# Expert rows weighted on ScalarE and added by accumulating scatters

**Trace summary.** The page is one execution under the profiler, slowest core; times in us unless marked ns, Lnnn a source line. Parts: engine busy times, 40 slices in busy tenths (PEclk is TensorE's granted clock), DMA queues, the critical chain, the costliest instruction groups (busy, mean ns, idle before and its releaser), DMA issues. The chain is left out here.

```text
span 1129.0 us, 14790 instructions
## 1 busy us (share of the span) xinstructions
PE 828.1 (73%) x3636; PEld 530.9 (47%) x3636; DVE 706.4 (63%) x1899; ACT 494.7 (44%) x1198; POOL 558.7 (49%) x591
## 2 busy tenths in 40 slices
PE   4699357776777878767777675799967159999950
PEld 2366234443444444444444433344454148888840
DVE  7666448787787887878878788822265932222226
ACT  0233666565665656656566511121143024444410
POOL 2011677777777777777777504000000037777730
PEclk9899559899988898998889896999978569999985
DMA  5011754344333344344343300260011012322338
GB/s 170 14 48 48 189 178 108 109 108 110 107 108 109 108 109 108 107 110 110 107 110 109 87 0 1 88 222 0 1 50 67 0 47 94 94 94 94 94 120 267
DMA packets 66873, 107.36 MB, mean 95 GB/s; under 512 B 16473, under 2 KB 49262, under 8 KB 66798
## 3 DMA queue, kind: packets, MB, share of 16 engines
q0 software_dynamic: 25728, 71.99, 22.7%
q1 hardware_dynamic: 41070, 34.50, 9.6%
HBM read 88.73 MB, written 17.72 MB: 94 GB/s over the span
## 5 line engine op out<-in xcount | busy, mean ns | idle before, releaser
L600 POOL DMA_INDIRECT steps_rows<-node_table,plan_step_srcI x416 | 396.8, 954 | 135.5 <-issue 114.2
L970 PE MATMUL steps_psHome<-steps_rows,steps_hotHome 128*128 128x272 f32 x832 | 308.0, 481 | 64.4 <-DVE edges_home L756 33.9
L756 DVE TENSOR_TENSOR edges_home<-edges_home,steps_psHome 128x272 f32 x416 | 180.0, 433 | 96.9 <-PE steps_psHome L970 71.4
L970 PEld LDWEIGHTS steps_psHome<-steps_rows,steps_hotHome 128*128 128x128 f32 x832 | 151.7, 216 | 151.1 <-DVE edges_home L756 85.5
L644 ACT ACTIVATE steps_away<-plan_iota,plan_negRel 128x128 bf16<-128x128 f32 x416 | 132.0, 389 | 0.0
L835 DVE TENSOR_TENSOR steps_rows<-steps_rows,steps_psExp 128x1024 f32<-128x1024 f32 x104 | 126.3, 1214 | 0.3 <-ACT steps_psExp L671 0.3
L1705 POOL DMA_INDIRECT experts_xg<-x_rows,dense_gatherI x60 | 67.8, 1129 | 109.4 <-POOLq L1884 91.5
L679 ACT CAST steps_hotHome<-steps_hot 128x512 f32<-128x512 bf16 x104 | 64.2, 617 | 66.2 <-PE steps_psHome L970 66.2
L1712 POOL DMA_INDIRECT expert_rows<-experts_zo,dense_scatterI x60 | 59.6, 993 | 36.4 <-DVE experts_zo L1766 26.4
L251 PE MATMUL project_psQKV<-nodes_wqkv,project_xnT_ring 128*128 128x512 f32 (+1 forms) x200 | 69.9, 493 | 0.0
L647 ACT ACTIVATE steps_hot<-steps_away 128x512 bf16<-128x512 bf16 x104 | 65.5, 630 | 3.3
(11 more groups left out here) (301 smaller groups left out, 1267.8 us busy)
## 6 DMA issues: line engine op xcount, KB each, us to landing
steps_rows<-node_table,plan_step_srcI POOLq DMA_INDIRECT x416, 2.8
experts_z<-expert_rows SPq DMA_DIRECT2D x12, 512.0 KB, 8.8
node_table<-project_qkv SPq DMA_DIRECT2D x25, 132.0 KB, 1.7
edges_x_rows<-node_table SPq DMA_DIRECT2D x1, 3200.0 KB
edges_x_rows<-in_x_dram SPq DMA_DIRECT2D x1, 3072.0 KB
dense_xN<-in_x_dram SPq DMA_DIRECT2D x1, 3072.0 KB
dense_ew<-in_L_ffn_expert_w_dram SPq DMA_DIRECT2D x4, 768.0 KB
x_rows<-route_x SPq DMA_DIRECT2D x6, 512.0 KB, 2.9
```

The source lines that it names most:

```text
L600: pool.indirect_dma_start(rows[b % RING][:, s, 0:ROW], None, io["table"], bass.IndirectOffsetOnAxis(plan["srcI"][:, b * SB + s:b * SB + s ...
L756: nc.vector.tensor_tensor(h, h, psHome[(k * SB + s) % BANKS][:, 0:HOME], ALU.add).then_inc(home_added, 1)
L970: nc.tensor.matmul(psHome[(k * SB + s) % BANKS][:, 0:HOME], hotHome[:, s // G % 2, s % G, :], rows[k][:, s, :], start=True, stop=True).the ...
```

**Timings so far.**

| | before |
|---|---|
| median of 3 runs | 1130.13 us |
| the profiled execution's own time | 1130.74 us |
| its span in the trace | 1129.0 us |
| busy PE, DVE, ACT, POOL | 828.1, 706.4, 494.7, 558.7 us |
| granted TensorE clock, mean | 0.875 |

**Task.**

```python
x = x + _L0_gnn_ref(_layernorm(x, axis=-1), edge_index, ...)
x = x + _L0_ffn_ref(_layernorm(x, axis=-1)[None], ...)[0]

# _L0_ffn_ref
rh = jax.nn.relu(features @ router_w1 + router_b1)
expert_logits = jax.nn.softmax(rh @ router_w2 + router_b2, axis=-1)
top_w, top_i = jax.lax.top_k(expert_logits, TOP_K)              # 2 of 6 experts
routing_weights = jax.nn.softmax(top_w, axis=-1)                # the gates
h1 = jax.nn.relu(jnp.einsum('bsd,edh->bseh', features, expert_w1) + expert_b1)
h2 = jax.nn.relu(jnp.einsum('bseh,ehf->bsef', h1, expert_w2) + expert_b2)
expert_out = jnp.einsum('bsef,efo->bseo', h2, expert_w3) + expert_b3
sel = jnp.take_along_axis(expert_out, top_i[:, :, :, None], axis=2)
combined = jnp.sum(sel * routing_weights[..., None], axis=2)
```

**Change tried.** Each row of the x2 table gets two more columns with the node's two gates, so a gather brings them along; VectorE picks the slot's gate (`pick`, `weigh`), and ScalarE multiplies the expert's rows by it (`scale_rows`). `route_nodes` also stores x1 in a DRAM table `sums`. The scatters add to the rows of `sums` (`compute_op=ALU.add`), and each tile's pair of scatters waits until the pair of the tile before has landed. At the end two copies from DRAM to DRAM make `sums` the output; the reload of the expert rows and the sum on VectorE are gone.

```diff
     xN, xnT, ident = wts["xN"], keep["xnT"], keep["ident"]
-    gate, gatherI, scatterI, expertI = (routed[n] for n in ("gate", "gatherI", "scatterI", "expertI"))
+    gate, pick, gatherI, scatterI, expertI = (routed[n] for n in ("gate", "pick", "gatherI", "scatterI", "expertI"))
     norm = {n: a.sb(f"norm2_{n}", [P, DC]) for n in ("var", "std", "scale", "shift")}
...
     owner_done = a.sem("owner_done")
+    sums_in = a.sem("sums_in")
+    gates_ready = a.sem("gates_ready")
+    gates_out = a.sem("gates_out")
     block = a.ctx.enter_context(nc.Block())
...
             sp.wait_ge(x2_ready, m + 1)
-            sp.dma_start(io["x2"][m * W:m * W + tiles * P, :].rearrange("(j p) d -> p j d", p=P), x2[:, k, 0:tiles, :]).then_inc(x2_out[k], 16)
+            sp.dma_start(io["x2"][m * W:m * W + tiles * P, 0:D].rearrange("(j p) d -> p j d", p=P), x2[:, k, 0:tiles, :]).then_inc(x2_out[k], 16)
+            sp.wait_ge(x1_ready, m + 2)
+            sp.dma_start(io["sums"][m * W:m * W + tiles * P, :].rearrange("(j p) d -> p j d", p=P), xN[:, m * MC:m * MC + tiles, :]).then_inc(sums_in, 16)
+        sp.wait_ge(gates_ready, 1)
+        with nc.allow_non_contiguous_dma(reason="two gates a row"):
+            sp.dma_start(io["x2"].rearrange("(j p) d -> p j d", p=P)[:, :, D:D + 2], gate[:]).then_inc(gates_out, 16)
         sp.wait_ge(x2_out[0], 16 * ((CHUNKS + 1) // 2))
         sp.wait_ge(x2_out[1], 16 * (CHUNKS // 2))
+        sp.wait_ge(sums_in, 16 * CHUNKS)
+        sp.wait_ge(gates_out, 16)
...
         nc.gpsimd.iota(stepsI[:], pattern=[[S, EMAX]], base=0, channel_multiplier=0).then_inc(iotas, 1)
-        nc.gpsimd.iota(spareI[:], pattern=[[P, SLOTC]], base=(2 * NT + 1) * P, channel_multiplier=1).then_inc(iotas, 1)
+        nc.gpsimd.iota(spareI[:], pattern=[[P, SLOTC]], base=(NT + 1) * P, channel_multiplier=1).then_inc(iotas, 1)
         nc.gpsimd.iota(tileNoI[:], pattern=[[1, ETILES]], base=0, channel_multiplier=0).then_inc(iotas, 1)
...
         flat = lambda t: t[:].rearrange("p e j -> p (e j)")
+        dve.wait_ge(exp_ready, 2)
+        c.link(nc.vector.tensor_scalar(dw[:], ew[:], 1.0, None, ALU.add))
+        c.link(nc.vector.reciprocal(gate[:, :, 0], dw[:]))
+        nc.vector.tensor_tensor(gate[:, :, 1], ew[:], gate[:, :, 0], ALU.mult).then_inc(gates_ready, 1)
         dve.wait_ge(ranked, 1)
...
         c.mark(nc.vector.scalar_tensor_tensor(second[:], row[:], -float(P), second[:], ALU.add, ALU.add))
-        c.mark(nc.vector.scalar_tensor_tensor(empty[:], row[:], -float(P), empty[:], ALU.add, ALU.add))
+        c.mark(nc.vector.tensor_scalar(pick[:, 1, :], owner[:, 1, :], NT + 0.5, None, ALU.is_gt))
+        c.mark(nc.vector.tensor_scalar(pick[:, 0, :], owner[:, 1, :], NT + 0.5, None, ALU.is_lt))
         c.join()
         nc.vector.tensor_scalar(gatherI[:], second[:], 0.0, None, ALU.max)
-        nc.vector.tensor_copy(scatterI[:], empty[:])
-        dve.wait_ge(exp_ready, 2)
-        c.link(nc.vector.tensor_scalar(dw[:], ew[:], 1.0, None, ALU.add))
-        c.link(nc.vector.reciprocal(gate[:, 0, :], dw[:]))
-        nc.vector.tensor_tensor(gate[:, 1, :], ew[:], gate[:, 0, :], ALU.mult)
+        nc.vector.tensor_tensor(scatterI[:], second[:], empty[:], ALU.add)
...
-    xN, ident = wts["xN"], keep["ident"]
-    gate, gatherI, scatterI, expertI = (routed[n] for n in ("gate", "gatherI", "scatterI", "expertI"))
+    ident = keep["ident"]
+    pick, gatherI, scatterI, expertI = (routed[n] for n in ("pick", "gatherI", "scatterI", "expertI"))
     ew12, ew3, eb3 = wts["ew12"], wts["ew3"], wts["eb3"]
     GRING = 3
-    xg = a.sb("xg", [P, GRING, 2, D])
+    xg = a.sb("xg", [P, GRING, 2, D + 2])
+    gates = a.sb("gates", [P, GRING, 2, 2])
+    weight = a.sb("weight", [P, GRING, 2])
     xgT = a.sb("xgT", [P, 2, DC, S])
...
     h2 = a.sb("h2", [P, 2, DC, S])
+    ze = a.sb("ze", [P, 2, 2, D])
     zo = a.sb("zo", [P, 2, 2, D])
-    z = [a.sb(f"z{k}", [P, NT, D]) for k in range(2)]
...
     zo_out = [a.sem(f"zo_out{i}") for i in range(2)]
-    z_in = [a.sem(f"z_in{i}") for i in range(CHUNKS)]
+    ze_ready = a.sem("ze_ready")
+    weight_ready = a.sem("weight_ready")
     chain = a.sem("chain")
-    out_ready = a.sem("out_ready")
     out_done = a.sem("out_done")
...
             sp.wait_ge(zo_out[k], 32 * len(range(k, ETILES, 2)))
-        for m in range(CHUNKS):
-            tiles = min(MC, NT - m * MC)
-            for k in range(2):
-                lo = (k * NT + m * MC) * P
-                if tiles == MC:
-                    sp.dma_start(z[k][:, m * MC:m * MC + MC, :], io["mixed"][lo:lo + W, :].rearrange("(j p) d -> p j d", p=P)).then_inc(z_in[m], 16)
-                else:
-                    sp.dma_start(z[k][0:NTAIL, NT - 1, :], io["mixed"][lo:lo + NTAIL, :]).then_inc(z_in[m], 16)
-        for m in range(CHUNKS - 1):
-            sp.wait_ge(out_ready, m + 1)
-            sp.dma_start(io["out"][m * W:m * W + W, :].rearrange("(j p) d -> p j d", p=P), xN[:, m * MC:m * MC + MC, :]).then_inc(out_done, 16)
-        sp.wait_ge(out_ready, CHUNKS)
-        sp.dma_start(io["out"][(NT - 1) * P:N, :], xN[0:NTAIL, NT - 1, :]).then_inc(out_done, 16)
-        sp.wait_ge(out_done, 16 * CHUNKS)
+        full = (N // P) * P
+        sp.dma_start(io["out"][0:full, :].rearrange("(p j) d -> p (j d)", p=P), io["sums"][0:full, :].rearrange("(p j) d -> p (j d)", p=P)).then_inc(out_done, 16)
+        sp.dma_start(io["out"][full:N, :], io["sums"][full:N, :]).then_inc(out_done, 16)
+        sp.wait_ge(out_done, 32)
...
                 pool.wait_ge(xT_done, i - GRING + 1)
+                pool.wait_ge(weight_ready, i - GRING + 1)
             for b in range(2):
...
         def scatter(i):
+            if i >= 1:
+                pool.wait_ge(zo_out[(i - 1) % 2], 32 * ((i - 1) // 2 + 1))
             for b in range(2):
...
                 pool.wait_ge(zo_ready, col + 1)
-                pool.indirect_dma_start(io["mixed"], bass.IndirectOffsetOnAxis(scatterI[:, col:col + 1], 0),
-                                        zo[:, i % 2, b, :], None).then_inc(zo_out[i % 2], 16)
+                pool.indirect_dma_start(io["sums"], bass.IndirectOffsetOnAxis(scatterI[:, col:col + 1], 0),
+                                        zo[:, i % 2, b, :], None, compute_op=ALU.add).then_inc(zo_out[i % 2], 16)
...
+        def scale_rows(i):
+            if i >= 2:
+                act.wait_ge(zo_out[i % 2], 32 * (i // 2))
+            for b in range(2):
+                act.wait_ge(ze_ready, 2 * i + b + 1)
+                nc.scalar.activation(zo[:, i % 2, b, :], ze[:, i % 2, b, :], ACT.Copy, scale=weight[:, i % GRING, b:b + 1]).then_inc(zo_ready, 1)
+
         keep_T(0)
...
                 keep_T(i + 1)
+            if i >= 1:
+                scale_rows(i - 1)
             relu(i, 1)
+        scale_rows(ETILES - 1)
...
+        def weigh(i):
+            k = i % GRING
+            dve.wait_ge(gathered[k], 32 * (i // GRING + 1))
+            if i >= GRING:
+                dve.wait_ge(zo_ready, 2 * (i - GRING) + 2)
+            c.link(nc.vector.tensor_tensor(gates[:, k, :, :], xg[:, k, :, D:D + 2], pick[:, :, 2 * i:2 * i + 2].rearrange("p c b -> p b c"), ALU.mult))
+            nc.vector.tensor_tensor(weight[:, k, :], gates[:, k, :, 0], gates[:, k, :, 1], ALU.add).then_inc(weight_ready, 1)
+
         def rows_out(i, e):
             if i >= 2:
-                dve.wait_ge(zo_out[i % 2], 32 * (i // 2))
+                dve.wait_ge(zo_ready, 2 * (i - 2) + 2)
             for b in range(2):
                 dve.wait_ge(e_done, 2 * i + b + 1)
-                nc.vector.tensor_tensor(zo[:, i % 2, b, :], psE[b][:, 0:D],
-                                        eb3[:, bass.ds(e, 1), :].rearrange("p a n -> p (a n)"), ALU.add).then_inc(zo_ready, 1)
+                if b == 0:
+                    dve.wait_ge(weight_ready, i + 1)
+                nc.vector.tensor_tensor(ze[:, i % 2, b, :], psE[b][:, 0:D],
+                                        eb3[:, bass.ds(e, 1), :].rearrange("p a n -> p (a n)"), ALU.add).then_inc(ze_ready, 1)
         e = [weights(0)]
+        weigh(0)
         for i in range(ETILES):
...
                 e.append(weights(i + 1))
+                weigh(i + 1)
             if i >= 1:
...
         rows_out(ETILES - 1, e[-1])
-
-        for m in range(CHUNKS):
-            tiles = min(MC, NT - m * MC)
-            dve.wait_ge(z_in[m], 32)
-            n = P if tiles == MC else NTAIL
-            for j in range(m * MC, m * MC + tiles):
-                c.mark(nc.vector.scalar_tensor_tensor(xN[0:n, j, :], z[0][0:n, j, :], gate[0:n, 0, j:j + 1], xN[0:n, j, :], ALU.mult, ALU.add))
-            c.join()
-            for j in range(m * MC, m * MC + tiles):
-                last = nc.vector.scalar_tensor_tensor(xN[0:n, j, :], z[1][0:n, j, :], gate[0:n, 1, j:j + 1], xN[0:n, j, :], ALU.mult, ALU.add)
-            last.then_inc(out_ready, 1)
...
                 if i >= 1:
-                    pe.wait_ge(zo_ready, 2 * (i - 1) + b + 1)
```

(7 more changed lines are left out.)

**Effect.** New time over old: 1.0059, so slower.

| | before | after |
|---|---|---|
| median | 1130.39 us (1129.2 to 1131.16, 6 runs) | 1137.11 us (1134.46 to 1139.14, 6 runs) |
| span of the profiled execution | 1129.0 us | 1135.9 us |

The ratio is 1.0059, 95% interval 1.0044 to 1.0073: the change makes the kernel 6.7 us slower.

A forecast was written before the change was run, and what follows sets the result against it. TensorE was taken to bound the kernel from 917 to 1083 us, then the serial tail; the scatter wait would set the changed loop's pace. 1130 - 21 (tail) + 26 (loop) = 1135, stated as 1134 us, range 1108 to 1162.

The forecast's parts named there:

- 26 us lost in the loop: Tile loop: period of 6.5 us instead of TensorE's 5.62 us, 29 times 0.88 us lost.
- The tail: After the tile loop: reload and VectorE's sum go, one 3.2 MB copy stays; ends near 1108 us, some 21 us saved.
- The extra stores of route_nodes cost nothing: In route_nodes, ahead of the tile loop: extra stores run where DMA has room, priced at nothing.
- An accumulating scatter lands later, 3.8 us by estimate: Scatters in the tile loop: accumulating must also read rows from DRAM, so landing 3.8 us against 2.41 us plain.
- The period is the larger of 5.62 and 2.7 + L: Tile loop: issues and gaps of 2.7 us plus landing L of 3.8 us make a tile 6.5 us.
- TensorE pays because ScalarE waits for the zo buffer ahead of its relus: Tile loop: ScalarE, waiting for zo, stands ahead of its own relus, so TensorE bears the 26 us.
- The other side: Tile loop: accumulate lands within 2.9 us, TensorE keeps 5.62 us, total 1109 us; chance of faster by over 0.2% 0.40.

**Why the prediction was right, and where its steps were not.**

The prediction said 1134 us, 21 us saved at the end and 26 us lost in the loop; measured were 1137.11 us, slower than 1130.39 us as forecast, with a chance of 0.52 against 0.40 for faster. In the traces the end gave 18.6 us and the loop cost 22.4 us. The rest, 3.1 us of the profiled difference, arose ahead of route_nodes, in code that the change does not touch. A loop of this length, and so the total, was forecast by a mechanism that was not the one at work.

The main cause of the slowdown is the accumulating scatter. GpSimd takes 1.61 us to issue one, where a plain one took 0.99 us, and beyond its gaps GpSimd had been idle for 0.11 us in a tile of 5.62 us. Two scatters, two gathers and four gaps are now 6.4 us, and TensorE keeps that pace, because the gathered rows reach it late (21 waits, 21.0 us, 8.3 us of it for the first tile, as before). With the add taken off the scatters, and nothing else, the kernel took 1108.69 us and a tile 5.62 us.

- *The tail* (the reload and VectorE's sum go, one copy of 3.2 MB stays): right in kind and nearly in size, 18.6 us and not 21. The copy took 11 us from issue to landing as estimated (9 + 2), and the last 53 rows, priced at about 2 us, landed 0.6 us after it; but two pairs of accumulating scatters 5.9 us apart, not one, still had to go out when TensorE did its last matmuls. With the wait between pairs removed by a second table, the end was 3.0 us shorter.
- *The extra stores of route_nodes cost nothing*: right, from its first iota to the first gather route_nodes took 92.3 us against 92.8 us.
- *An accumulating scatter lands later, 3.8 us by estimate*: right, the median was 3.8 us, and 2.4 us without the add. The forecast put the extra time down to the read of the rows; the profile shows that 0.6 us of it is the longer issue, which the landing time contains, and not what the rest is.
- *The period is the larger of 5.62 and 2.7 + L, L being the landing, so that the wait for the pair before is the limit*: this step failed. Landing times in these views count from the start of the issue, so the second issue and the gap ahead of it were counted double; put together from the trace of the last tiles, the wait gives 5.8 us, not 6.5. And the issue of a scatter was taken as unchanged at 0.97 us, when it grew to 1.6 us, and the sum of GpSimd's own issues, 6.4 us a tile, stands nowhere in the forecast. That this sum came so near to the 6.5 us of the wrong limit is luck, and so is the good total. The run in which even and odd tiles scatter into two tables, so that no pair waits for the pair before, shows it: 1133.8 us and still 6.4 us a tile. With the gathers moved off GpSimd and the wait kept, the kernel took 1127.16 us and 6.3 us a tile in mid-loop, where the landing had grown to 4.2 us; with both done, 1106.04 us and 5.62 us. There are two limits close together, GpSimd's issue first and the wait right under it.
- *TensorE pays because ScalarE waits for the zo buffer ahead of its relus*: not in this kernel, where TensorE waited for gathered rows. It showed only when the gathers were taken off GpSimd: there ScalarE waited 19 times, 60.9 us, for a scatter to land before it wrote the next `zo`, and the psE matmuls waited for its relus 15 times, 9.9 us.
- *The other side, 1109 us if the accumulate were as quick as a plain scatter*: its size was right, 1108.69 us with plain scatters; its condition was not met.

The wait between pairs is there since neighbouring tiles can add to the same row. Only tiles of different experts can, as a node has each expert at most once, so a wait at every tile is more than the sum needs; waiting only where the expert changes was not tried. The Trainium skill, page "DMA: Bandwidth & Descriptors", section "Rules for kernel authors", says that an accumulating DMA reads its destination and writes it later, so that another write in between is lost, and tells to wait for the earlier DMA's semaphore. No run here shows such a loss; what the wait costs is shown, 3.0 us at the end and 0.5 us in the loop while GpSimd sets the pace.

**What to carry to other kernels.**

Before an operation is put on a DMA that GpSimd issues, add up GpSimd's issues and gaps in one period of the loop, at the duration the new kind of DMA will have; an engine that shows 76% busy (30.29 us of 40), with a gap of 0.3 us to each issue, may have nothing left: 29 issues and 29 gaps are 39.0 us of the 40. Work moved from a serial tail (41.8 us once) into a loop is paid once a pass: here 0.78 us times 29 is 22.6 us, more than the 18.6 us that the tail gave. When two limits are close, take both away in one run besides each alone: in loop and end together they brought 3.5 us (the wait) and 3.6 us (the gathers) alone, and 24.9 us together. These are times of stages in the profiles: the medians fell by 3.3, 10.0 and 31.1 us, but the last two hold a loop that started 6.9 and 4.0 us sooner, with SyncE loading the first rows, and some 2 us from ahead of route_nodes.

**What the runs showed of the hardware.**

- Accumulating into DRAM rows costs at every stage of the DMA, for the same 128 rows of 1 KB: issue 1.61 us against 0.99 us on GpSimd, landing 3.8 us against 2.4 us, 5760 packets more for 60 scatters (96 each), and a busy share of the DMA engines of 0.52 against 0.30 at fewer bytes a second (0.32 in the changed kernel with only the add taken off). Landing counts from the start of the issue; from its end the last pairs took 3.68 - 1.56 = 2.1 us, and the plain one ahead of the reload 2.41 - 0.97 = 1.4 us. The Trainium skill, page "DMA: Bandwidth & Descriptors", section "Anatomy of one DMA — SWDGE (gpsimd) path", calls descriptor generation a small, variable part of a DMA's 2 us; if GpSimd's busy time in an issue is taken for that part, the trace differs for these scatters: it is 1.6 us, and it is not hidden but the limit.
- The landing of an accumulating scatter is not one figure. In the changed kernel, beside GpSimd's gathers, both scatters of a mid-loop pair landed in 3.8 us, and 3.68 us were seen at the end with no gather beside. Where SyncE loaded the rows and GpSimd issued only scatters, the first of a pair still took 1.55 us to issue and 3.7 to 3.8 us to land, but the second took 1.86 us and 4.2 us with the wait kept, 2.07 us and 4.7 us without it. The cause is open.
- A copy of 3.1 MB from DRAM to DRAM, in 128 runs of 24 KB, landed in 11.0 us, beside one of 53 KB.
